# Two queues instead of one for the first inputs of a two-layer transformer kernel

### What does this kernel compute?

```python
x = x + jnp.tanh(g_xattn[0]) * _L0_xattn_ref(_layernorm(x), ctx_512, ctx_512, q_norm_w, k_norm_w, w_out)
x = x + jnp.tanh(g_ffn[0]) * _L0_ffn_ref(_layernorm(x), router_scale, gate_w, gate_up, down, per_expert_scale)
x = x + jnp.tanh(g_xattn[1]) * _L1_xattn_ref(_layernorm(x), ctx_512, Wq, w_kc_q, w_kc_kv, W_qr, W_kr, Wo)
x = x + jnp.tanh(g_ffn[1]) * _L1_ffn_ref(_layernorm(x), gate_w, up_w, down_w, gate_scale, up_scale, down_scale)

# _L0_xattn_ref: 16 query heads of 16, 4 key heads, rotary embedding, causal mask
q = _rms_norm(q, q_norm_w)
k = _rms_norm(k, k_norm_w)
q = q * cos + _rotate_half(q) * sin
k = k * cos + _rotate_half(k) * sin
scores = jnp.where(causal, jnp.einsum('bgnqd,bgkd->bgnqk', qg, k) * scale, -1e30)
```

### Which lines change?

The transfers of x, of the rotated x and of the mask are issued by ScalarE, ahead of its first wait, on ScalarE's DMA queue. SyncE issues the two pieces of early_inputs and goes on with the weights. The data, the destinations and the semaphores are the same.

```diff
@@ block.sync
             sp.dma_start(early[:, 0:E_FIRST], a["early"][:, 0:E_FIRST]).then_inc(s_first, 16)
-            sp.dma_start(x[:], a["x"]).then_inc(s_x, 16)
             sp.dma_start(early[:, E_FIRST:E_END], a["early"][:, E_FIRST:E_END]).then_inc(s_early, 16)
-            sp.dma_start(xrot[:], a["x_rot"]).then_inc(s_xr, 16)
-            sp.dma_start(mask[:], a["mask"]).then_inc(s_mask, 16)
             edge = (0, L_HALF, L_WQ, L_WQ + H * C // 2, L_WKV, L_END)
@@ block.scalar
+            A.dma_start(x[:], a["x"]).then_inc(s_x, 16)
+            A.dma_start(xrot[:], a["x_rot"]).then_inc(s_xr, 16)
+            A.dma_start(mask[:], a["mask"]).then_inc(s_mask, 16)
             act.wait_ge(s_first, 16)
             load_table(0, ACT.Exp)
```

### What does the profiler show before the change?

The page is one execution under the profiler, slowest core; times in us unless marked ns, Lnnn a source line. Parts: engine busy times, 40 slices in busy tenths (PEclk is TensorE's granted clock), DMA queues, the critical chain, the costliest instruction groups (busy, mean ns, idle before and its releaser), DMA issues.

```text
span 127.3 us, 2303 instructions; the slowest of 8 cores (126.6 to 127.3 us)
## 1 busy us (share of the span) xinstructions
PE 117.3 (92%) x860; PEld 97.5 (77%) x862; DVE 90.6 (71%) x226; ACT 63.9 (50%) x122; POOL 43.8 (34%) x49
## 2 busy tenths in 40 slices
PE   5948999999989999999999999989997999999970
PEld 2236686978669999999999999869893559749960
DVE  0669479325878443996989768975589989875861
ACT  4065446262466626737563524463479685424820
POOL 5638300007070899964499500000038200000010
PEclk9995589999999999999999999999999999999997
DMA  4999999999999958096298960000000000000002
GB/s 98 206 310 303 313 323 345 322 329 330 326 326 331 340 190 238 17 228 162 86 198 180 302 230 0 0 3 5 0 0 0 5 0 0 0 0 0 0 5 82
DMA packets 4906, 19.54 MB, mean 153 GB/s; under 512 B 544, under 2 KB 1184, under 8 KB 4256
## 3 DMA queue, kind: packets, MB, share of 16 engines
q1 hardware_dynamic: 4896, 19.40, 50.4%
HBM read 19.13 MB, written 0.26 MB: 152 GB/s over the span
## 4 chain that ended last, share of the span: by engine, by line
PE 72%; DVE 14%; DMA 5%; issue 3%; POOL 2%; ACT 1%; SPq 1%
PE bank L1154 18%; PE bank L1165 10%; DMA early_inputs<-in_early 5%; PE bank L1191 5%; PE bank L1265 5%; PE bank L1219 5%; PE bank L1100 4%; PE bank L1077 4%; PE bank L1212 3%; PE bank L1019 3%; PE bank L1271 2%; PE bank L1001 2%; PE bank L1033 2%; PE bank L1010 2%; DVE prob_sum L698 1%
## 5 line engine op out<-in xcount | busy, mean ns | idle before, releaser
L427 POOL TENSOR_TENSOR expert_lo<-expert_raw,expert_hi 128x512 fp32r<-128x512 f32 x16 | 22.3, 1423 | 27.8 <-ACT expert_hi L828 20.0
L1165 PE MATMUL bank<-expert_raw,layer_weights 128*128 128x256 f32 x64 | 15.1, 382 | 0.0
L1154 PE MATMUL bank<-yT_hi,expert_hi 128*128 128x256 f32 x64 | 14.1, 302 | 0.0
L1154 PE MATMUL bank<-yT_hi,expert_lo 128*128 128x256 f32 x64 | 12.8, 281 | 0.0
L1154 PE MATMUL bank<-yT_lo,expert_hi 128*128 128x256 f32 x64 | 12.7, 280 | 0.0
L1165 PEld LDWEIGHTS bank<-expert_raw,layer_weights 128*128 128x128 f32 x64 | 11.6, 190 | 1.3
L1100 PE MATMUL bank<-zeros_bf 128*128 128x512 bf16 x33 | 11.1, 500 | 1.4 <-POOL zeros_bf L396 1.3
L828 ACT ACTIVATE expert_hi<-expert_raw 128x1024 fp32r<-128x1024 f32 x8 | 8.5, 1058 | 6.5 <-DMA expert_raw<-in_experts 6.5
L1154 PEld LDWEIGHTS bank<-yT_hi,expert_hi 128*128 128x128 f32 x64 | 10.2, 189 | 0.3
L641 DVE TENSOR_TENSOR layer_weights<-q_cos_sin,bank 128x256 f32<-128x256 f32 x16 | 6.5, 413 | 4.9 <-ACT q_cos_sin L868 4.9
L868 ACT ACTIVATE q_cos_sin<-bank 128x256 f32<-128x256 f32 x16 | 5.9, 379 | 8.2 <-PE bank L1154 8.2
(11 more groups left out here) (165 smaller groups left out, 267.5 us busy)
## 6 DMA issues: line engine op xcount, KB each, us to landing
expert_raw<-in_experts SPq DMA_DIRECT2D x8, 512.0 KB, 11.9
layer_weights<-in_layer SPq DMA_DIRECT2D x2, 1536.0 KB, 14.6
layer_weights<-in_layer SPq DMA_DIRECT2D x1, 2560.0 KB, 13.6
ffn_raw<-in_ffn SPq DMA_DIRECT2D x3, 768.0 KB, 20.6
layer_weights<-in_layer SPq DMA_DIRECT2D x2, 1024.0 KB, 19.2
expert_raw<-in_experts SPq DMA_DIRECT2D x8, 256.0 KB, 9.5
next_inputs<-in_next SPq DMA_DIRECT2D x1, 528.0 KB, 13.2
kv_in<-in_kv SPq DMA_DIRECT2D x1, 512.0 KB, 24.2
```

The source lines that it names most:

```text
L427: G.tensor_tensor(wlo[:, e % RING, cols], raw[:, e % RING, cols], whi[:, e % RING, cols].bitcast(FP32), ALU.subtract).then_inc(s_wl, 1)
L1154: last = mm(dst, ww[:, c, o:o + P], yy[:, c], start=(j + c == 0), stop=(j == 2 and c == CT - 1))
L1165: last = mm(ps_d[e][t], act_[:, e % 2, f, t * P:(t + 1) * P], w[:, f], start=(f == 0), stop=(f == 1))
```

### How long did it take before?

| What | Value |
| --- | --- |
| Median of 3 runs | 129.88 us (129.66 to 140.36) |
| Profiled execution: time, span of its slowest core | 129.57 us, 127.3 us |
| Spans of the 8 cores | 126.6 to 127.3 us |
| Busy: TensorE products, weight loads | 117.3 us (92%), 97.5 us (77%) |
| Busy: VectorE, ScalarE, GpSimd | 90.6 us (71%), 63.9 us (50%), 43.8 us (34%) |
| Moved by DMA in the span | 19.54 MB, mean 153 GB/s |
| Chain that ended last, by engine | PE 72%, DVE 14%, DMA 5% |
| DMA on that chain | early_inputs 5% |

### Did it help?

Slower: a run takes 1.7% more time than it did.

The kernel with the change took 131.94 us, median of 4 runs (131.66 to 132.14), against 129.77 us before: a ratio of 1.0169, with a 95% interval of 1.0143 to 1.0195. It is slower, by about 2.2 us. In a few executions told of here (140.36 and 142.76 us for the kernel before, 139.54 to 144.48 us once each in three experiments) the chip was in a slower state with a lower granted clock; the ratios and the experiments' times leave them out.

A forecast was written before the change was run, and what follows sets the result against it. It took the arrival of the first inputs as the bound: 0.81 us of sharing against 0.45 us of earlier issue, the second piece some 0.35 us later, the end within a few tenths: 130.0 us, range 128.9 to 131.1.

The forecast's parts named there:

- The bound of this stretch: Where the change acts, first inputs' arrival bounds the kernel: the second piece of early_inputs lands at 8.35 us, TensorE's transposes follow.
- The failed step: Second piece of early_inputs: issued about 0.45 us earlier, sharing with the rotated x costs 0.81 us; lands some 0.35 us later.
- The forecast that the rotated x lands over 1 us earlier: Before VectorE's multiply: the rotated x lands about with the second piece, over 1 us earlier, and no longer sets the multiply.
- the forecast 9.98: VectorE's multiply of the rotated x: set by GpSimd's second product, 8.75 and 1.23 us, against 10.01 us before.
- the likeliest case: Whole kernel: second piece some 0.35 us later, end within a few tenths, 130.0 us; chance 0.94 of within 2%.
- The stretch of low clock: Products at a lower granted clock: 1 us more, counted only with both queues slowing early_inputs fully.
- the case that was held unlikely: Early_inputs slowed fully: 416 KB more, 1.8 us, plus 1 us clock, 132.7 us; slower by over 2% given 0.03.
- the end of the kernel: Everything behind the first inputs' path, over 110 us, is led by TensorE and stays.
- The engines that transfer were indeed full from 3 us on: Transfer engines busy from 3 us on, at 228 GB/s then 315, so a second queue has few idle engines to fill.

### Why was the prediction wrong?

The forecast was 130.0 us, within a few tenths of before; measured were 131.94 us against 129.77.

**Main cause, shown.** ScalarE's queue serves x, its rotated copy and the mask from the first microsecond on, row by row in turn with early_inputs on SyncE's queue, so the inputs behind which TensorE's first products stand land later. The first piece of early_inputs came at 4.6 to 6.7 us instead of 3.4 to 4.1 on the eight cores, the second at 8.4 to 10.0 instead of 7.9 to 8.5, and the first product of the keys started at 8.7 to 11.1 us instead of 7.9 to 8.5. With x alone moved, so that only the first piece had a neighbour at the start, the kernel was 2.25% slower (ratio 1.0225, 1.0145 to 1.0305), all of the loss or more. With the rotated x at that place instead, the mask behind it, and x back where it was, it was 2.31% slower (1.0190 to 1.0272), and 1.13% (1.0078 to 1.0149) with the same transfers issued half a microsecond later, for the most part clear of the first piece.

**The bound of this stretch (the second piece of early_inputs is what TensorE waits for)** was right for the kernel before. The first piece does not stand in its chain, but it sat close behind: VectorE's statistics of the keys, which start with it, were done at 7.1 to 7.9 us on the eight cores, and TensorE's first product of the keys started at 7.9 to 8.5. Once late, it led on three cores: on core 3 VectorE's start on it went from 4.0 to 6.8 us, and the keys then waited for VectorE's statistics until 10.91 us.

**The failed step: the rotated x beside the second piece as the only sharing, 0.81 us of added transfer less 0.45 us of earlier issue, so the piece at 8.7 us.** x beside the first piece was put at nothing: it was not in the sum at all, and it made that piece 0.5 to 2.7 us later, core by core. On the core that was read the second piece came at 8.78 us, as computed, but that was luck: one core stood for eight, and on four of the others it landed at 9.6 to 10.0 us. The time is that of the slowest core, and a second queue spreads the cores, from 126.6 to 129.4 us where they had been within 0.7 us.

**The forecast that the rotated x lands over 1 us earlier, and that this frees VectorE's multiply of it,** failed too. It landed at 9.96 us on that core, against 9.92. Bytes at the common rate was the wrong measure; a queue with small rows got one row for each of the other queue's, however large. Nor had the multiply, at 10.01 us before, waited for it on that core: VectorE was busy until then with the multiply of x itself, which waits for GpSimd's first product of the rotation weights. Before and after:

```profile
9.08 0.84 DVE L520 SCALAR_TENSOR_TENSOR q_cos_sin<-x_res,mean_var,cos_sin_qw 128x256 f32<-128x256 f32 x1 [1.18 <-POOL cos_sin_qw L411]
...
9.50 0.84 DVE L517 SCALAR_TENSOR_TENSOR q_cos_sin<-x_res,mean_var,cos_sin_qw 128x256 f32<-128x256 f32 x1 [1.12 <-POOL cos_sin_qw L408]
```

So the multiply of the rotated x followed the second piece, to 10.34 us, and did not stay at the forecast 9.98. The forecast set the end of GpSimd's second product against the start of the multiply before; that product had ended at 9.64 us before. On three other cores VectorE had waited 0.2 to 0.4 us for the rotated x.

**The mask** was not in the sum of the likeliest case. Behind x and its copy it met weights with rows of 12,288 bytes, and its 1,280-byte rows took turns with those: it landed at 14.8 to 16.1 us and made TensorE wait 0.6 to 0.7 us on two cores. It is not the main cause: with the mask alone put back, the kernel was still 1.52% slower (1.0100 to 1.0203), and with those weights in rows of 3,072 bytes, which brought the mask to 10.4 to 12.2 us, still 1.61% (1.0123 to 1.0199).

**The stretch of low clock** was given 1 us, with no row behind it, and only in the case that was held unlikely, where all 672 KB stand ahead of the second piece (132.7 us). That case had the right direction. How large the clock's part is, two cores of the same execution show, with the second piece at 8.7 to 8.8 us on both and both waiting for the mask. Stretches of core 2 (129.4 us): length, busy time of PE, PEld, DVE, ACT, POOL, granted clock of TensorE, DMA share, GB/s (in brackets the number of instructions):

```profile
10.00:11.00 1.00, 0.85 (x8) 0.66 (x6) 0.96 (x4) 1.00 (x3) 0.76 (x3) 0.81 0.93 259
11.00:12.00 1.00, 0.41 (x2) 0.41 (x3) 1.00 (x4) 0.52 (x2) 0.90 (x2) 0.50 1.11 346
...
14.00:15.00 1.00, 0.41 (x1) 0.00 (x0) 0.35 (x1) 0.55 (x2) 0.01 (x1) 0.50 1.06 297
...
16.00:17.00 1.00, 1.00 (x4) 0.82 (x3) 0.00 (x0) 0.00 (x0) 0.00 (x0) 0.50 0.95 332
...
20.00:21.00 1.00, 0.78 (x4) 0.66 (x3) 0.54 (x1) 0.00 (x0) 0.00 (x0) 0.57 0.97 352
```

and of core 5 (127.4 us):

```profile
8.00:9.00 1.00, 0.29 (x2) 0.29 (x2) 0.34 (x2) 0.81 (x3) 0.26 (x1) 0.90 1.04 303
...
14.00:15.00 1.00, 0.89 (x3) 0.00 (x0) 0.79 (x3) 0.12 (x2) 0.00 (x0) 0.50 0.99 333
15.00:16.00 1.00, 0.46 (x2) 0.42 (x3) 0.00 (x0) 0.72 (x2) 0.00 (x0) 0.69 1.19 342
16.00:17.00 1.00, 1.00 (x8) 0.87 (x7) 0.15 (x1) 0.00 (x0) 0.00 (x0) 1.00 0.83 336
```

Both fall from 2.4 to 1.2 GHz. Core 5 is back at 15.6 us, core 2 only at 20.9: 10.2 us of low clock against 6.8, and a span 2.0 us longer. So on core 2, which set the time of this execution, both pieces were only half a microsecond late, and the wait for the mask and the longer low clock made the rest; the two cores with the latest first piece (6.6 and 6.7 us) ended at 128.5 us. In 22 runs of the kernel before, none of 176 core records had a mean clock under 0.9625; after the change 8 of 32 had, and in each of its four runs the slowest core was one of them. With the mask alone moved it was 1 of 40, with the mask alone put back 3 of 32, with x alone moved 6 of 24, with the rotated x and the mask 11 of 32. The slowest core of a run averaged 127.2 us before and 129.6 us after; without those cores it would have been 128.35 us. By this estimate, of 2.4 us about 1.2 are inputs that come later, and about 1.3 are the longer stretch of low clock on one or more cores of a run. That the late inputs bring the longer stretch is read from these counts and not shown core by core: core 5 had the same landings without it. Why one core gets it and its neighbour does not was not separated.

What was right: the end of the kernel, behind the first attention, did not change (104.5 to 105.0 us on every core, before and after, from the first product of L1019 to the end), and ScalarE lost nothing by the issues (its table load, which does not wait for early_inputs, moved from 0.73 to 2.14 us, ahead of a wait that ended at 4.67). The engines that transfer were indeed full from 3 us on (a busy share of 1.00 or more in the two stretches read before), so a second queue had no idle capacity to win. The Trainium skill, "DMA: Bandwidth & Descriptors", section "Issuing engines are not separate DMA queues", says that DMAs issued by different engines run on the same transfer engines, interleaved, and that only issue time is saved. This case agrees on the issue time, 0.47 us; beside it the first piece landed up to 2.7 us later on one core.

### What carries over to other kernels?

In this kernel, with the transfer engines busy, a second queue added no speed; it took the order away. Inputs that one queue delivers in the order of need should stay behind one another. What moves to another queue would have to be needed late and be issued late enough not to run beside the first inputs; no run here tried that: the mask, needed late but issued at once, still cost about 1%. Read the landings of every core, not only of the slowest, and give an input that sits just behind the critical one its own term in the sum.

### What did the runs show of the hardware?

- Two queues took turns by row: 25 rows of 12,288 bytes and 27 of 1,280 started in the same microsecond. A small transfer that met large rows was starved: the mask landed at 14.8 to 16.1 us instead of 9.9 to 10.8, and with a quarter of the row size on the other queue at 10.4 to 12.2.
- A transfer issued later on the second queue did not take turns with what the first queue had been given well before it. x, issued on ScalarE's queue at 2.18 us instead of 0.74, started its first rows only at 4.7 to 6.8 us (with the mask back on SyncE's queue) or 5.8 to 8.4 us (with all three on ScalarE's), after the weights' first rows on SyncE's queue on all cores but one and behind most rows of the second piece; it landed at 12.8 to 14.9 us, and the kernel took 138 to 139 us. With the mask back on SyncE's queue, these 1.44 us of later issue cost over 7 us. The runs do not show what holds such rows back.
- Cores reacted differently to the same program: after the change the first piece landed at 4.6 us on three cores and at 6.6 to 6.7 us on two others. On the late ones one last row ended 1.0 to 1.6 us after all the others of the piece.
- In the profiled executions the low clock near the start lasted 6.8 us on every core before, and 10.2 us on one core after; with x at 12.8 us or later, and TensorE idle for over 5 us while the clock was low, it lasted 13.7 us on 14 of 16 cores. It can be shorter too: 3.4 us on a core with a mean clock of 0.986, and 32 of the 176 records of the kernel before have that mean, against 1 of 32 after the change.
